# Decoder layer on one core: the attention jobs of both kinds in one sequence over two shared sets of buffers, self results through DRAM

## The chip, the cores and the metric

One core of one Trainium2 chip. The metric is the device time of one execution in microseconds; a kernel's time is the median of its runs.

## The reference

Batches of 128 sequences, 128 tokens, 256 features, 16 heads of 16. Cross attention takes keys and values from `ctx`; its mask sets scores to 1e-9.

```python
x = x + self_attn(layernorm(x))            # q, k, v, out projections with biases, softmax, 16 heads
x = x + cross_attn(layernorm(x), ctx, ctx, mask)   # scores = where(mask == 0, 1e-9, q k / 4)
h = gelu(layernorm(x) @ ternary(W_fc).T)   # 256 -> 1024
x = x + (layernorm(h) * ln_w + ln_b) @ ternary(W_proj).T
```

`ternary(W)` rounds W over its mean magnitude to -1, 0 or 1.

## The kernel before

The 128 batches go in 32 groups of 4. Each group is one self job and one cross job, so there are 64 attention jobs, and after them a feed-forward part with a loop of its own. The attention part is a sequence of slots: even slots have the scores and maxima of a self job, odd slots those of a cross job, and beside them the exponentials and weighted sums of the job one slot older, of the other kind. The projections of the next job and the output product of the last one lie in the same slot. Cross job g has its maxima in slot 2g + 9 and self job g in slot 2g + 4, so slots 4 to 8 hold maxima and exponentials of self jobs alone and slots 68 to 72 those of cross jobs alone; in slots 9 to 67 both halves are filled, one by each kind. Pieces of the setup (the tables of the mask, the ternary weights) stand between the slots up to slot 6. A self result goes straight into the source tile of the cross chain; cross results are stored to DRAM for the feed-forward part.

Of the kernel before, what the change touches and what calls it, by code (L numbers as in the profile page):

```python
# [16 lines left out]
P = 128  # L17
# [28 lines left out]
PREPARED = 18944  # L46
# [56 lines left out]
def decoder_layer_kernel(nc, ins, out):  # L103
    x2_dram = nc.dram_tensor("x2_scratch", (B, S, D), F32, kind="Internal").ap()
    with ExitStack() as stack, nc.Block() as block:
# [3 lines left out]
        att = attention(nc, stack, ins, sh, x2_dram, prep)  # L109
# [4 lines left out]
        LAST = 2 * (NG + 4)  # L114

        @block.sync
        def _(sp):
            att.load_first(sp)
            prep.load_weights(sp)
            att.slots(lambda s: att.sync(sp, s), 0, 3)  # L120
            att.await_primed(sp, 1)
            att.slots(lambda s: att.sync(sp, s), 3, 5)
            att.await_primed(sp, 2)
            att.slots(lambda s: att.sync(sp, s), 5, 8)
            att.await_primed(sp, 8)
            att.slots(lambda s: att.sync(sp, s), 8, LAST)
            mlp.load_first(sp)
            mlp.sync(sp, -1)
            att.slots(lambda s: att.sync(sp, s), LAST, LAST + 2)
            mlp.unrolled(sp, lambda i: mlp.sync(sp, i))  # L130
            mlp.await_stores(sp)

        @block.gpsimd
        def _(pool):
            prep.constants(pool)
            att.slots(lambda s: att.gpsimd(pool, s), 0, 2)
            att.slots(lambda s: att.gpsimd(pool, s, prep.bo_done), 2, 3)
            att.slots(lambda s: att.gpsimd(pool, s), 3, LAST)
            mlp.gpsimd(-1)
            att.slots(lambda s: att.gpsimd(pool, s), LAST, LAST + 2)  # L140
            mlp.steps(pool, mlp.gpsimd)

        @block.scalar
        def _(act):
            prep.load_small(act)
            att.slots(att.scalar, 0, 3)
            prep.weights_high(act)
            att.slots(att.scalar, 3, 4)
            prep.magnitudes(act)
            att.slots(att.scalar, 4, 6)  # L150
            prep.projection_out(act)
            att.slots(att.scalar, 6, LAST)
# [5 lines left out]
        def _(dve):  # L158
            att.slots(att.vector, 0, 2)
            att.prime_queries(dve, 0, prep.consts)  # L160
            prep.mask_parts(dve)
            att.prime_queries(dve, 1, prep.consts)
            prep.weights_low(dve)
            att.slots(att.vector, 2, 4)
            att.prime_values(dve)
            prep.ternary(dve)
            prep.tables(dve)
            att.slots(att.vector, 4, 6)
            prep.ternary_out(dve)
            prep.tables_out(dve)  # L170
            att.prime_cross(dve)
            att.slots(att.vector, 6, LAST)
# [24 lines left out]
def setup(nc, program, ins, sh):  # L197
# [5 lines left out]
    with ExitStack() as stack:  # L203
# [4 lines left out]
        neg = sb("neg", [P, 2, F * KT])  # L208
        wpT32 = sb("wpT32", [P, FT, D])
# [3 lines left out]
        lnB = sb("lnB", [P, FT, P])  # L213
# [10 lines left out]
        wout = sb("wout", [P, 2, KT, D])  # L224
        identO = sb("identO", [P, P])
# [11 lines left out]
        m_done, mc_done, cnt_done = sem("m_done"), sem("mc_done"), sem("cnt_done")  # L237
        scaled, bv_turned, order_done, bv_split, bo_mm, bo_done = sem("scaled"), sem("bv_turned"), sem("order_done"), sem("bv_split"), sem("bo_mm"), sem("bo_done")
# [71 lines left out]
        def weights_high(act):  # L310
# [4 lines left out]
            act.wait_ge(scaled, 1)  # L315

        def mask_parts(dve):
# [3 lines left out]
            nc.vector.tensor_scalar(maskc[:, :], maskc[:, :], 0.0, None, ALU.is_equal).then_inc(mc_done, 1)  # L321
            dve.wait_ge(mc_done, 1)
# [15 lines left out]
        def weights_low(dve):  # L338
# [4 lines left out]
            nc.vector.tensor_scalar(bcol[:, :, :], bcol[:, :, :], WS, None, ALU.mult).then_inc(scaled, 1)  # L343
# [25 lines left out]
        def ternary(dve):  # L369
# [21 lines left out]

            dve.wait_ge(total_done, 1)
# [6 lines left out]
            for n in range(2):  # L399
                nc.vector.tensor_scalar(neg[:, n], fnat[:, n], nthr[:, n:n + 1], None, ALU.is_lt).then_inc(neg_done, 1)  # L400
                dve.wait_ge(neg_done, n + 1)
                nc.vector.scalar_tensor_tensor(fnat[:, n], fnat[:, n], thr[:, n:n + 1], neg[:, n],
# [7 lines left out]
        def mask_products(pe):  # L410
# [12 lines left out]
            pe.wait_ge(m_out, 1)  # L423

        def turn_ternary(pe, maxima_out, exp_done):
# [3 lines left out]

            pe.wait_ge(maxima_out, 1)  # L430
            pe.wait_ge(exp_done, 8)
# [5 lines left out]
            for half in range(2):  # L437
                if half:
                    pe.wait_ge(fc_out, 1)
                for t in range(4 * half, 4 * half + 4):  # L440
# [5 lines left out]
        def magnitudes(act):  # L446
            act.wait_ge(f_in, 32)
            for n in range(2):
                nc.scalar.activation(neg[:, n], fnat[:, n], ACT.Abs, accum_out=asum[:, n:n + 1]).then_inc(abs_done, 1)
# [33 lines left out]
        def await_tables(pe):  # L483
            pe.wait_ge(pj_out, 4)
            pe.wait_ge(c2_done, 1)
# [5 lines left out]
        prep.magnitudes, prep.projection_out = magnitudes, projection_out  # L491
        prep.table_products, prep.tables, prep.tables_out, prep.await_tables = table_products, tables, tables_out, await_tables
        prep.consts, prep.w_lo, prep.bo_done = consts, w_lo, bo_done
        return prep


class Chain:
# [3 lines left out]
    def __init__(self, name, sb, sem, first_weight):  # L501
        n = name
        self.cross = name == "cross"
        self.wq, self.wk, self.wv, self.wo = range(first_weight, first_weight + 4)
        self.which = 1 if self.cross else 0
# [16 lines left out]

        self.stats_done = sem(n + "_stats_done")
# [26 lines left out]
        if self.cross:  # L550
            self.den_ready = sem("cross_den_ready")
# [10 lines left out]
def attention(nc, program, ins, sh, x2_dram, prep):  # L562
# [8 lines left out]
    ctx_groups = ins.ctx.rearrange("(n b) s d -> n s b d", b=G)  # L571
    x2_groups = x2_dram.rearrange("(n b) s d -> n s b d", b=G)
    with ExitStack() as stack:
        sb, ps, sem = allocators(nc, stack, program)
        slf = Chain("self", sb, sem, 0)
        xn = sb("xn", [P, G, D])
        xs = sb("xs", [P, 2, G, D], F16)
        crs = Chain("cross", sb, sem, 4)
# [5 lines left out]
        chl = sb("ctx_hl", [P, 2, 2, G, KT, S], F16)  # L584
# [9 lines left out]
        x_loaded, c_loaded, cs_hi, cs_lo = sem("self_loaded"), sem("c_loaded"), sem("cs_hi"), sem("cs_lo")  # L594
        c_turned = sem("c_turned")
        m_turned, earg_ready, ew_ready, ecnt_ready = sem("m_turned"), sem("earg_ready"), sem("ew_ready"), sem("ecnt_ready")
        u_mm, ue_ready, stored = sem("u_mm"), sem("ue_ready"), sem("stored")

        def present(g):

            return g if not isinstance(g, int) or 0 <= g < NG else None

        class Slot:
# [5 lines left out]
            def __init__(self, a, b, ga, gb, ra, rb):  # L609
                self.a, self.b, self.ga, self.gb, self.ra, self.rb = a, b, present(ga), present(gb), ra % 2, rb % 2  # L610
                self.go, self.gt = present(ga - 1), present(ga + 1)
                self.gq, self.gl = present(gb + 1), present(gb + 2)

        def slots(program, first, last):

            for n in range(first, last):
                i = n // 2 - 2
                program(Slot(crs, slf, i - 2, i, i, i) if n % 2 else Slot(slf, crs, i, i - 3, i, i + 1))

        def stacked_by(jobs):  # L620

            return 16 * (STACK_DMAS * jobs + min(jobs, 2))

        def stack_rows(sp, ch, g, ring, block):
# [3 lines left out]
            sp.wait_ge(done, 4 * g + count)  # L628
            for j in range(FT // 2):
                rows = slice(2 * HD * j, 2 * HD * (j + 1))  # L630
                sp.dma_start(ch.stk[block::STEP, ring, :, j], ch.qk[rows, parts]).then_inc(ch.stacked, 16)
            if block == 0:
                blank = ch.stk[2 * STEP - 1::2 * STEP, ring, 1, 0, 0:1].broadcast_to([H, FT, T])
                for first in (STEP - 1, 2 * STEP - 1)[:2 if g < 2 else 1]:
                    sp.dma_start(ch.stk[first::2 * STEP, ring, 0].rearrange("p j k t -> p (j k) t"), blank).then_inc(ch.stacked, 16)

        def sp_slot(sp, s):
            a, b = s.a, s.b

            def turn(split, to, done):  # L640
                sp.dma_start(to.rearrange("p a b k s -> p (a b k) s"), split[:, :, :, :].rearrange("p a b d -> p (a b d)"),
                             transpose=True).then_inc(done, 16)

            def turn_context():
                if a.cross and s.gt is not None:
                    sp.wait_ge(cs_lo, s.gt + 1)
                    wait(sp, crs.v_mm, 2 * s.gt - 2)
                    turn(xs, chl[:, 1 - s.ra], c_turned)

            def turn_input():  # L650
                if s.gt is not None:
                    sp.wait_ge(a.xs_lo, s.gt + 1)
                    if a.cross:
                        wait(sp, crs.qk_mm, 4 * s.gt - 2)
                    else:
                        wait(sp, slf.v_mm, 2 * s.gt - 2)
                    turn(xs, a.xhl[:, (1 - s.ra) % a.rings], a.x_turned)

            def stacks(*blocks):
                if s.gq is not None:  # L660
                    for block in blocks:
                        stack_rows(sp, b, s.gq, 1 - s.rb, block)

            def load():
                if b.cross:
                    if s.gt is not None and present(s.gt + 1) is not None:
                        x_group = x_groups[s.gt + 1]
                        sp.wait_ge(slf.xb_ready, s.gt + 1)
# [806 lines left out]
```

## Time and profile before

| What | Value |
|---|---|
| Time, median of 3 | 2437.36 us (2436.73 to 2437.51) |
| Profiled execution | 2437.61 us, span 2435.8 us |
| PE busy | 2179.8 us (89%) |
| DVE busy | 1982.2 us (81%) |
| ACT busy | 1602.7 us (66%) |
| POOL busy | 1048.5 us (43%) |
| Hardware DMA queue | 273.24 MB, 48.9% of 16 engines' span |

PE is TensorE, DVE VectorE, ACT ScalarE and POOL GpSimd. The maxima of the last cross job are read at 1819.2 us, and what follows is the end of attention and the feed-forward part. Busy shares are averages over parts with different limits. The slots are told apart in the trace by the last maxima and exponentials of each: slot 4 ends at 72.5 us, slot 5 at 91.0 us, slot 8 at 168.9 us, slot 66 at 1698.6 us, slot 71 at 1819.8 us.

### The profile page before, as it was taken

To read this page: it belongs to the slowest core of one execution; us is meant where nothing else is said; L and a number is where in the kernel's file an instruction comes from. 1 tells how busy PE (TensorE), PEld (TensorE's weight loads), DVE (VectorE), ACT (ScalarE), POOL (GpSimd) and SP (SyncE) were. 2 spreads that over 40 slices of the span, in tenths; PEclk is the share of its full clock that TensorE was granted. 3 is DMA by queue.
4 is the path that set the end of the run, shared out by engine and by line. 5 is a ranking of instruction groups with operands and counts; after the bars stand their busy time and mean duration, and the time that the engine had idled before them with its cause. 6 is when DMAs were issued, how large, how long until landed. Compare 5 with 4: busy or idle time off the path is not lost.

```text
span 2435.8 us, 70100 instructions
## 1 busy us (share of the span) xinstructions
PE 2179.8 (89%) x29033; PEld 1452.0 (60%) x29033; DVE 1982.2 (81%) x3903; ACT 1602.7 (66%) x2354; POOL 1048.5 (43%) x849
## 2 busy tenths in 40 slices
PE   3679999999999999999999999998765999999999
PEld 2436556656656655665665665665533777777776
DVE  6568888888888888888888888888644887878786
ACT  2356666666666666666666666666524787878776
POOL 3144444444443443444444444343313545454543
PEclk8799999999999999999999999999998999999999
DMA  5265655665555656555566555664322333333332
GB/s 148 50 136 125 136 126 127 133 133 133 131 134 130 128 133 134 131 135 127 128 132 133 133 131 133 132 124 107 83 52 60 88 86 95 86 95 86 95 87 61
DMA packets 439068, 277.45 MB, mean 114 GB/s; under 512 B 287121, under 2 KB 389393, under 8 KB 438801
## 3 DMA queue, kind: packets, MB, share of 16 engines
q1 hardware_dynamic: 435696, 273.24, 48.9%
q8 instruction: 205, 3.36, 0.6%
q10 hardware_dynamic: 3104, 0.34, 0.1%
q14 instruction: 63, 0.51, 0.1%
HBM read 54.87 MB, written 33.55 MB: 36 GB/s over the span
## 4 chain that ended last, share of the span: by engine, by line
PE 58%; DVE 26%; issue 9%; ACT 5%; DMA 1%; POOL 1%; DVEq 0%; SPq 0%; ACTq 0%; POOLq 0%
PE product_bank L1069 14%; PE ybk L1400 9%; PE hbk L1424 9%; DVE out_bank L907 5%; PE out_bank L1046 5%; PE tbk L1414 5%; DVE cross_mx L875 4%; DVE self_mx L875 4%; ACT prob L775 4%; PE score_bank L1011 3%; DVE att L922 3%; PE score_bank L991 3%; PE exp_bank L991 3%; PE exp_bank L1130 2%; PE exp_bank L1029 2%
## 5 line engine op out<-in xcount | busy, mean ns | idle before, releaser
L775 ACT ACTIVATE prob<-exp_bank 128x1024 f32<-128x1024 f32 x512 | 523.0, 1021 | 252.4 <-PE exp_bank L1029 244.0
L875 DVE TENSOR_REDUCE cross_mx<-score_bank 128x8 f32<-128x1024 f32 x256 | 310.8, 1214 | 110.1 <-PE score_bank L1011 110.1
L703 POOL TENSOR_TENSOR xs<-xn,xs 128x1024 f16<-128x1024 f32 x64 | 136.3, 2129 | 609.4 <-ACT xs L802 609.4
L875 DVE TENSOR_REDUCE self_mx<-score_bank 128x8 f32<-128x1024 f32 x256 | 310.6, 1213 | 85.0 <-PE score_bank L1011 85.0
L703 POOL TENSOR_TENSOR ahl<-attT,ahl 128x512 f16<-128x512 f32 x128 | 148.0, 1156 | 309.8 <-ACT ahl L780 309.8
L1384 DVE SCALAR_TENSOR_TENSOR ghl<-tbk,lnwc,ghl 128x512 f16<-128x512 f32 x256 | 188.1, 735 | 99.9 <-ACT ghl L1315 99.8
L1424 PE MATMUL hbk<-wfcT,ffn_xhl 128*128 128x512 f16 x1024 | 262.3, 379 | 6.4 <-ACT hid L1321 3.6
L1400 PE MATMUL ybk<-wpT,ghl 128*128 128x256 f16 x2048 | 260.4, 273 | 0.8 <-DVE ffn_y L1369 0.7
L1400 PEld LDWEIGHTS ybk<-wpT,ghl 128*128 128x128 f16 x2048 | 197.9, 98 | 66.1 <-DVE ghl L1384 0.9
L1315 ACT ACTIVATE ghl<-tbk,lnwc 128x512 f16<-128x512 f32 x256 | 174.1, 681 | 67.5 <-PE tbk L1414 67.5
L907 DVE STREAM_TRANSPOSE out_bank<-out_bank 128x512 f32<-128x512 f32 x256 | 183.3, 716 | 35.1 <-PE out_bank L1046 35.1
L1076 PE MATMUL product_bank<-WT,ahl 128*128 128x256 f16 x1536 | 194.8, 278 | 5.8 <-POOL ahl L703 4.8
L991 PE MATMUL exp_bank<-maskBT,pick 64*128 64x512 bf16 x1024 | 155.2, 382 | 50.0 <-ACT prob L775 35.5
L1345 DVE BATCH_NORM_STATS2 hstats<-hid 128x6 f32<-128x512 f32 x256 | 174.1, 680 | 14.2 <-ACT hid L1321 14.1
L1069 PE MATMUL product_bank<-self_xhl,WT 128*128 128x512 f16 x768 | 184.1, 383 | 0.7 <-DVE self_qk L881 0.6
L1321 ACT ACTIVATE hid<-hbk 128x512 f32<-128x512 f32 x256 | 152.4, 596 | 48.9 <-PE hbk L1424 41.7
L991 PE MATMUL score_bank<-maskB,pick 64*128 64x512 bf16 x1024 | 157.1, 386 | 23.7 <-DVE cross_mx L875 23.7
L765 ACT ACTIVATE cross_qk<-product_bank,bcol 128x512 f16<-128x512 f32 x128 | 87.9, 687 | 130.3 <-PE product_bank L1069 130.3
L1076 PEld LDWEIGHTS product_bank<-WT,ahl 128*128 128x128 f16 x1536 | 142.6, 99 | 36.3 <-POOL ahl L703 5.1
L1414 PE MATMUL tbk<-ident,hid 128*128 128x128 f32 x1024 | 153.5, 273 | 0.7 <-ACT hid L1321 0.7
L1011 PE MATMUL score_bank<-self_stk 64*128 64x128 f16 x2048 | 103.3, 222 | 47.1 <-DVE self_mx L875 37.3
L1046 PE MATMUL out_bank<-prob,cross_vals 128*32 128x128 f32 x4096 | 140.9, 276 | 3.5 <-ACT prob L775 3.5
(167 smaller groups left out, 4570.2 us busy)
## 6 DMA issues: line engine op xcount, KB each, us to landing
self_stk<-self_qk SPq DMA_DIRECT2D x384, 128.0 KB, 2.7
cross_stk<-cross_qk SPq DMA_DIRECT2D x384, 128.0 KB, 2.7
self_src<-in_x SPq DMA_DIRECT2D x32, 512.0 KB, 4.5
ctx_in<-in_ctx SPq DMA_DIRECT2D x32, 512.0 KB, 5.6
x_scratch<-xn SPq DMA_DIRECT2D x32, 512.0 KB, 4.7
ffn_src<-x_scratch SPq DMA_DIRECT2D x32, 512.0 KB, 3.8
out<-ffn_y SPq DMA_DIRECT2D x32, 512.0 KB, 3.6
self_stk<-self_stk SPq DMA_DIRECT2D x34, 128.0 KB, 2.7
```

The source lines that it names most:

```text
L703: nc.gpsimd.tensor_tensor(out, src, hi, ALU.subtract).then_inc(lo_ready, 1)
L775: act.activation(prob[:, p % 3], ebank[:, :, :], ACT.Exp, scale=EXP_SCALE).then_inc(b.exp_done, 1)
L875: dve.tensor_reduce(a.mx[:, g * H:(g + 1) * H].rearrange("p (r e j) -> p r e j", r=2, e=2)[:, :, eight], sbank[:, :, :].rearrange("p r (j ...
L907: dve.transpose(obank[:, 1], obank[:, 0]).then_inc(ch.o_turned, 1)
L991: pe.matmul(bank[:, r].rearrange("p (b s) -> p b s", b=G), sh.pick[rows, h], mask[rows, h].unsqueeze(1).broadcast_to([HALF, G, S]), start= ...
L1046: last = pe.matmul(obank[VW * jq:VW * (jq + 1), 0, g * S:(g + 1) * S], b.vals[:, at:at + VW], prob[:, (2 * qd + jq // 2) % 3, jq % 2, g * ...
L1069: last = pe.matmul(pbank[:, n % 2].rearrange("p (b s) -> p b s", b=G), sh.WT[:, (b.wq, b.wk)[n // 2], wp, kt, n % 2 * P:(n % 2 + 1) * P], ...
L1076: last = pe.matmul(pbank[:, g // 2, g % 2 * D:(g % 2 + 1) * D], stationary(part, g, kt), sh.WT[:, w, wp, kt, :], start=(k == 0 and kt == 0 ...
L1384: dve.scalar_tensor_tensor(ghl[:, LO, s], tbk[:, TURN_BANK[s]], sh.lnwc[:, s:s + 1], ghl[:, HI, s], ALU.mult, ALU.subtract).then_inc(glo_r ...
L1400: last = pe.matmul(ybk[:, b], ghl[:, part, t, b * S:(b + 1) * S], sh.wpT[:, t], start=(t == 0 and part == HI and b % 2 == 0), stop=(t == F ...
L1414: last = pe.transpose(tbk[:, TURN_BANK[s], b * S:(b + 1) * S], hid[:, 1 - half, b, s * P:(s + 1) * P], sh.ident[:, :])
L1424: last = pe.matmul(hbk[:, s % 2], xhl[:, half, part, s // 2, kt], sh.wfcT[:, kt, s % 2 * HF:(s % 2 + 1) * HF], start=(part == HI and kt == ...
```

## The change

All 64 jobs stand in one list: six self jobs, then cross and self jobs in turn, then the last six cross jobs. Slot n has the maxima of job n, the exponentials of job n - 1, the output product of job n - 2, the projections of job n + 1, the normalisation of job n + 2 and the moments of job n + 3. Jobs with even numbers use one set of buffers and jobs with odd numbers the other, whatever their kind. The `qk` buffer is now one for both, the transposed context has three places. Every self result is stored to a DRAM scratch, and the cross job of that group loads it. The setup stands ahead of slot 0, between slots -3 to -1.

```diff
-PREPARED = 18944
+PREPARED = 29600
+LEAD = 6
+CTX_RINGS = 3
...
-        LAST = 2 * (NG + 4)
+        LAST = 2 * NG
 
         @block.sync
         def _(sp):
             att.load_first(sp)
             prep.load_weights(sp)
-            att.slots(lambda s: att.sync(sp, s), 0, 3)
+            att.slots(lambda s: att.sync(sp, s), -3, -1)
             att.await_primed(sp, 1)
-            att.slots(lambda s: att.sync(sp, s), 3, 5)
-            att.await_primed(sp, 2)
-            att.slots(lambda s: att.sync(sp, s), 5, 8)
+            att.slots(lambda s: att.sync(sp, s), -1, 0)
             att.await_primed(sp, 8)
-            att.slots(lambda s: att.sync(sp, s), 8, LAST)
+            att.load_context(sp)
+            att.slots(lambda s: att.sync(sp, s), 0, LAST)
...
             prep.load_small(act)
-            att.slots(att.scalar, 0, 3)
+            att.slots(att.scalar, -3, -1)
             prep.weights_high(act)
-            att.slots(att.scalar, 3, 4)
             prep.magnitudes(act)
-            att.slots(att.scalar, 4, 6)
+            att.slots(att.scalar, -1, 0)
             prep.projection_out(act)
-            att.slots(att.scalar, 6, LAST)
+            att.slots(att.scalar, 0, LAST)
             mlp.scalar(-1)
             att.slots(att.scalar, LAST, LAST + 2)
             mlp.steps(act, mlp.scalar)
 
         @block.vector
         def _(dve):
-            att.slots(att.vector, 0, 2)
-            att.prime_queries(dve, 0, prep.consts)
+            att.prime_queries(dve, att.even, 0, prep.consts)
+            att.slots(att.vector, -3, -2)
             prep.mask_parts(dve)
-            att.prime_queries(dve, 1, prep.consts)
+            att.slots(att.vector, -2, -1)
             prep.weights_low(dve)
-            att.slots(att.vector, 2, 4)
-            att.prime_values(dve)
             prep.ternary(dve)
+            att.slots(att.vector, -1, 0)
+            prep.mask_tables(dve)
             prep.tables(dve)
-            att.slots(att.vector, 4, 6)
             prep.ternary_out(dve)
             prep.tables_out(dve)
-            att.prime_cross(dve)
-            att.slots(att.vector, 6, LAST)
+            att.prime_values(dve, att.even)
+            att.prime_queries(dve, att.odd, 0, prep.consts)
+            att.prime_queries(dve, att.even, 1, prep.consts)
+            att.prime_queries(dve, att.odd, 1, prep.consts)
+            att.prime_values(dve, att.odd)
+            att.slots(att.vector, 0, LAST)
...
             prep.turn_weights(pe)
-            att.slots(att.tensor, 0, 4)
+            prep.total(pe)
+            att.slots(att.tensor, -3, 0)
             prep.mask_products(pe)
-            att.slots(att.tensor, 4, 6)
-            prep.turn_ternary(pe, att.maxima_out, att.exp_done)
+            prep.turn_ternary(pe, att.even.qk_lo)
             prep.table_products(pe)
             prep.await_tables(pe)
-            att.slots(att.tensor, 6, LAST + 2)
+            att.slots(att.tensor, 0, LAST + 2)
...
+        def total(pe):
             pe.wait_ge(abs_done, 2)
             pe.wait_ge(bo_done, 1)
             nc.tensor.matmul(bank[:, 0, 0:2], ones[:, :], asum[:, :], start=True, stop=True).then_inc(total_done, 1)
-            pe.wait_ge(gamma_done, 1)
...
+class Job:
+
+
+    def __init__(self, cross, g, n):
+        self.cross, self.g, self.n, self.k = cross, g, n, n // 2
+        self.wq, self.wk, self.wv, self.wo = range(4 if cross else 0, 8 if cross else 4)
+        self.which = 1 if cross else 0
...
-        self.rings = 1 if self.cross else 2
-        self.xhl = sb(n + "_xhl", [P, self.rings, 2, G, KT, S], F16)
-        self.qk = sb(n + "_qk", [P, 4, KT, T], F16)
-        self.stk = sb(n + "_stk", [P, 2, 2, FT // 2, KT, T], F16)
+        self.xhl = sb(n + "_xhl", [P, 2, 2, G, KT, S], F16)
...
+    kinds = [(False, g) for g in range(LEAD)]
+    for g in range(NG - LEAD):
+        kinds += [(True, g), (False, g + LEAD)]
+    kinds += [(True, g) for g in range(NG - LEAD, NG)]
+    jobs = [Job(cross, g, n) for n, (cross, g) in enumerate(kinds)]
+    crosses = [job for job in jobs if job.cross]
...
-        slf = Chain("self", sb, sem, 0)
+        even_stk = sb("even_stk", [P, 2, 2, FT // 2, KT, T], F16)
+        even = Chain("even", sb, sem)
+        odd = Chain("odd", sb, sem)
         xn = sb("xn", [P, G, D])
         xs = sb("xs", [P, 2, G, D], F16)
-        crs = Chain("cross", sb, sem, 4)
+        qk = sb("qk", [P, 4, KT, T], F16)
+        odd_stk = sb("odd_stk", [P, 2, 2, FT // 2, KT, T], F16)
+        even.stk, odd.stk = even_stk, odd_stk
         att = sb("att", [P, KT, T])
         attT = sb("attT", [P, KT, T])
         ahl = sb("ahl", [P, 2, KT, T], F16)
         prob = sb("prob", [P, 3, 2, T])
         cin = sb("ctx_in", [P, G, D])
-        chl = sb("ctx_hl", [P, 2, 2, G, KT, S], F16)
+        chl = sb("ctx_hl", [P, CTX_RINGS, 2, G, KT, S], F16)
         rec = sb("rec", [P, QUADS, G * BLOCKS])
         ew = sb("ew", [P, BLOCKS, G, QUADS])
         ue = sb("ue", [P, BLOCKS, G, QUADS, HD + 1])
...
-            def __init__(self, a, b, ga, gb, ra, rb):
-                self.a, self.b, self.ga, self.gb, self.ra, self.rb = a, b, present(ga), present(gb), ra % 2, rb % 2
-                self.go, self.gt = present(ga - 1), present(ga + 1)
-                self.gq, self.gl = present(gb + 1), present(gb + 2)
+
+            def __init__(self, n):
+                job = lambda i: jobs[i] if 0 <= i < len(jobs) else None
+                self.a, self.b = (odd, even) if n % 2 else (even, odd)
+                self.past, self.out, self.exp, self.max = job(n - 3), job(n - 2), job(n - 1), job(n)
...
             def turn_context():
-                if a.cross and s.gt is not None:
-                    sp.wait_ge(cs_lo, s.gt + 1)
-                    wait(sp, crs.v_mm, 2 * s.gt - 2)
-                    turn(xs, chl[:, 1 - s.ra], c_turned)
+                if s.norm and s.norm.cross:
+                    sp.wait_ge(cs_lo, s.norm.g + 1)
+                    if s.norm.g >= CTX_RINGS:
+                        former = crosses[s.norm.g - CTX_RINGS]
+                        sp.wait_ge(chain(former).v_mm, 2 * former.k + 2)
+                    turn(chl[:, s.norm.g % CTX_RINGS], c_turned)
 
             def turn_input():
-                if s.gt is not None:
-                    sp.wait_ge(a.xs_lo, s.gt + 1)
-                    if a.cross:
-                        wait(sp, crs.qk_mm, 4 * s.gt - 2)
-                    else:
-                        wait(sp, slf.v_mm, 2 * s.gt - 2)
-                    turn(xs, a.xhl[:, (1 - s.ra) % a.rings], a.x_turned)
+                if s.norm:
+                    sp.wait_ge(a.xs_lo, s.norm.k + 1)
+                    wait(sp, a.v_mm, 2 * (s.norm.k - 1))
+                    turn(a.xhl[:, s.norm.k % 2], a.x_turned)
 
             def stacks(*blocks):
-                if s.gq is not None:
+                if s.proj:
                     for block in blocks:
-                        stack_rows(sp, b, s.gq, 1 - s.rb, block)
+                        stack_rows(sp, b, s.proj, block)
 
             def load():
-                if b.cross:
-                    if s.gt is not None and present(s.gt + 1) is not None:
-                        x_group = x_groups[s.gt + 1]
-                        sp.wait_ge(slf.xb_ready, s.gt + 1)
-                        sp.dma_start(slf.src[:, :, :], x_group).then_inc(x_loaded, 16)
-                elif s.gt is not None and present(s.gt + 1) is not None:
-                    ctx_group = ctx_groups[s.gt + 1]
-                    sp.wait_ge(cs_lo, s.gt + 1)
+                if s.load:
+                    source = (x1_groups if s.load.cross else x_groups)[s.load.g]
+                    if s.load.cross:
+                        sp.wait_ge(x1_stored, 16 * (s.load.g + 1))
+                    wait(sp, a.xb_ready, s.load.k)
+                    sp.dma_start(a.src[:, :, :], source).then_inc(a.loaded, 16)
+
+            def load_next_context():
+                if s.norm and s.norm.cross and s.norm.g + 1 < NG:
+                    ctx_group = ctx_groups[s.norm.g + 1]
+                    sp.wait_ge(cs_lo, s.norm.g + 1)
                     sp.dma_start(cin[:, :, :], ctx_group).then_inc(c_loaded, 16)
 
             def store():
-                if a.cross and s.go is not None:
-                    x2_group = x2_groups[s.go]
-                    sp.wait_ge(crs.y_ready, s.go + 1)
-                    sp.dma_start(x2_group, xn[:, :, :]).then_inc(stored, 16)
+                if s.out:
+                    target = (x2_groups if s.out.cross else x1_groups)[s.out.g]
+                    sp.wait_ge(a.y_ready, s.out.k + 1)
+                    sp.dma_start(target, xn[:, :, :]).then_inc(stored_by(s.out), 16)
...
             def residual():
-                if s.go is not None:
-                    pool.wait_ge(a.op_out, s.go + 1)
-                    if not a.cross:
-                        wait(pool, crs.xb_ready, s.go)
-                    nc.gpsimd.tensor_tensor(xn[:, :, :] if a.cross else crs.src[:, :, :], xn[:, :, :], a.xb[:, 1 - s.ra],
-                                            ALU.add).then_inc(a.y_ready, 1)
+                if s.out:
+                    pool.wait_ge(a.op_out, s.out.k + 1)
+                    nc.gpsimd.tensor_tensor(xn[:, :, :], xn[:, :, :], a.xb[:, s.out.k % 2], ALU.add).then_inc(a.y_ready, 1)
 
             def biased():
-                if s.gt is not None:
-                    if s.go is not None:
-                        pool.wait_ge(a.y_ready, s.go + 1)
+                if s.norm:
+                    if s.out:
+                        pool.wait_ge(a.y_ready, s.out.k + 1)
                     if bias_done is not None:
                         pool.wait_ge(bias_done, 1)
-                    nc.gpsimd.tensor_tensor(a.xb[:, 1 - s.ra], a.src[:, :, :], sh.boB[:, a.which:a.which + 1, :].broadcast_to([P, G, D]),
-                                            ALU.add).then_inc(a.xb_ready, 1)
+                    if s.max:
+
+                        pool.wait_ge(a.negm_ready, s.max.k + 1)
+                    bias = sh.boB[:, s.norm.which:s.norm.which + 1, :].broadcast_to([P, G, D])
+                    nc.gpsimd.tensor_tensor(a.xb[:, s.norm.k % 2], a.src[:, :, :], bias, ALU.add).then_inc(a.xb_ready, 1)
...
+            def await_store():
+                if s.past:
+                    act.wait_ge(stored_by(s.past), 16 * (s.past.g + 1))
+
             def tile(n):
-                if s.gq is not None:
-                    act.wait_ge(b.qk_mm, 4 * s.gq + n + 1)
-                    if n == 0:
-                        wait(act, b.stacked, stacked_by(s.gq))
-                    act.activation(b.qk[:, 1 + n // 2, n % 2], pbank[:, n % 2], ACT.Identity,
-                                   bias=sh.bcol[:, 2 * b.which + n // 2, n % 2:n % 2 + 1]).then_inc(b.qk_hi, 1)
+                if s.proj:
+                    act.wait_ge(b.qk_mm, 4 * s.proj.k + n + 1)
+                    if n == 0 and s.max:
+                        act.wait_ge(a.stacked, stacked_by(s.max.k + 1))
+                    act.activation(qk[:, 1 + n // 2, n % 2], pbank[:, n % 2], ACT.Identity,
+                                   bias=sh.bcol[:, 2 * s.proj.which + n // 2, n % 2:n % 2 + 1]).then_inc(b.qk_hi, 1)
...
+            def split_context():
+                if s.norm and s.norm.cross:
+                    act.wait_ge(c_loaded, 16 * (s.norm.g + 1))
+                    if s.proj:
+                        act.wait_ge(b.x_turned, 16 * (s.proj.k + 1))
+                    act.activation(xs[:, HI], cin[:, :, :], ACT.Copy).then_inc(cs_hi, 1)
+
...
-                    if b.cross:
-                        dve.wait_ge(slf.y_ready, s.gl + 1)
-                    else:
-                        dve.wait_ge(x_loaded, 16 * s.gl + 16)
+                if s.mom:
+                    dve.wait_ge(b.loaded, 16 * (s.mom.k + 1))
...
-            masked_values()
-            outputs(a, s.go, 3)
+            if s.out and s.out.cross and s.exp and s.exp.cross:
+                outputs(a, s.out, 3)
+                masked_values()
+            else:
+                masked_values()
+                outputs(a, s.out, 3)
...
+                    pe.wait_ge(a.stacked, stacked_by(s.max.k + 1))
+                    if s.exp:
+                        pe.wait_ge(b.mT_out, s.exp.k + 1)
+                        if s.exp.cross:
+                            pe.wait_ge(earg_ready, s.exp.g + 1)
...
-            sp.wait_ge(before.stored, 16 * (NG - 1))
+            sp.wait_ge(before.stored, 16 * (NG - 2))
```

## Rows read from the trace of the kernel before

**Rows 1.** Busy time by stretch of the span; columns as headed.

```profile
core 0: us, PE busy (x) PEld busy (x) DVE busy (x) ACT busy (x) POOL busy (x), PEclk, DMA share, GB/s
72.50:91.00 18.50, 13.02 (x221) 7.34 (x220) 9.01 (x18) 12.30 (x15) 0.44 (x1) 1.00 0.57 136
91.00:100.60 9.60, 7.43 (x52) 6.44 (x48) 4.78 (x13) 3.77 (x4) 2.24 (x5) 1.00 0.01 2
100.60:168.90 68.30, 39.81 (x469) 23.35 (x470) 45.67 (x67) 29.60 (x42) 26.69 (x20) 0.88 0.44 96
168.90:1698.60 1529.70, 1420.96 (x22463) 917.90 (x22467) 1336.26 (x2308) 1028.31 (x1384) 665.61 (x542) 1.00 0.59 131
1722.80:1819.80 97.00, 70.89 (x979) 42.07 (x981) 53.90 (x85) 37.67 (x52) 23.05 (x17) 0.91 0.28 66
```

**Rows 2.** Mask products in the page's costliest groups.

```profile
L991 PE MATMUL exp_bank<-maskBT,pick 64*128 64x512 bf16 x1024 | 155.2, 382 | 50.0 <-ACT prob L775 35.5
...
L991 PE MATMUL score_bank<-maskB,pick 64*128 64x512 bf16 x1024 | 157.1, 386 | 23.7 <-DVE cross_mx L875 23.7
```

**Rows 3.** Timeline of VectorE at the end of the setup.

```profile
100.56 4.50 DVE L1184 COPY cross_stk<-sel 128x4096 f16<-128x4096 f16 x2
```

More of the change, by code:

```diff
@@ L108, in decoder_layer_kernel @@
         prep = setup(nc, stack, ins, sh)
-        att = attention(nc, stack, ins, sh, x2_dram, prep)
+        att = attention(nc, stack, ins, sh, x1_dram, x2_dram, prep)
         mlp = ffn(nc, stack, sh, x2_dram, out, att)
-        LAST = 2 * (NG + 4)
+        LAST = 2 * NG
         @block.sync
@@ L448, in magnitudes @@
             for n in range(2):
-                nc.scalar.activation(neg[:, n], fnat[:, n], ACT.Abs, accum_out=asum[:, n:n + 1]).then_inc(abs_done, 1)
+                wait(act, abs_done, n)
+                nc.scalar.activation(neg[:, :], fnat[:, n], ACT.Abs, accum_out=asum[:, n:n + 1]).then_inc(abs_done, 1)
         def projection_out(act):
@@ L494, in setup, with __init__ @@
         return prep
+class Job:
[3 more added lines that the diff above has]
+        self.which = 1 if cross else 0
 class Chain:
-    def __init__(self, name, sb, sem, first_weight):
+    def __init__(self, name, sb, sem):
         n = name
-        self.cross = name == "cross"
-        self.wq, self.wk, self.wv, self.wo = range(first_weight, first_weight + 4)
-        self.which = 1 if self.cross else 0
         self.src = sb(n + "_src", [P, G, D])
@@ L521, in __init__ @@
         self.negmT = sb(n + "_negmT", [H, T], F16)
+        self.loaded = sem(n + "_loaded")
         self.stats_done = sem(n + "_stats_done")
@@ L549, in __init__ @@
         self.o_turned = sem(n + "_o_turned")
-        if self.cross:
-            self.den_ready = sem("cross_den_ready")
+        self.den_ready = sem(n + "_den_ready")
         self.rec_ready = sem(n + "_rec_ready")
@@ L603, in attention, with chain @@
[L603 to L612 removed]
+        u_mm, ue_ready, x1_stored, stored = sem("u_mm"), sem("ue_ready"), sem("x1_stored"), sem("stored")
+        def chain(job):
+            return odd if job.n % 2 else even
@@ L614, in slots, with stored_by @@
+        def stored_by(job):
+            return stored if job.cross else x1_stored
+        class Slot:
+            def __init__(self, n):
+                job = lambda i: jobs[i] if 0 <= i < len(jobs) else None
+                self.a, self.b = (odd, even) if n % 2 else (even, odd)
+                self.past, self.out, self.exp, self.max = job(n - 3), job(n - 2), job(n - 1), job(n)
+                self.proj, self.norm, self.mom, self.load = job(n + 1), job(n + 2), job(n + 3), job(n + 4)
         def slots(program, first, last):
@@ L616, in slots, with stacked_by, stack_rows @@
             for n in range(first, last):
[L617 to L624, printed above, removed]
+                program(Slot(n))
+        def stacked_by(count):
+            return 16 * (STACK_DMAS * count + min(count, 2))
+        def stack_rows(sp, ch, job, block):
+            ring = job.k % 2
@@ L627, in stack_rows @@
             parts, done, count = ((slice(1, 3), ch.qk_hi, 4), (slice(0, 3, 2), ch.qk_lo, 2), (slice(1, 4, 2), ch.qk_lo, 4))[block]
-            sp.wait_ge(done, 4 * g + count)
+            sp.wait_ge(done, 4 * job.k + count)
             for j in range(FT // 2):
                 rows = slice(2 * HD * j, 2 * HD * (j + 1))
-                sp.dma_start(ch.stk[block::STEP, ring, :, j], ch.qk[rows, parts]).then_inc(ch.stacked, 16)
+                sp.dma_start(ch.stk[block::STEP, ring, :, j], qk[rows, parts]).then_inc(ch.stacked, 16)
@@ L632, in stack_rows @@
             if block == 0:
                 blank = ch.stk[2 * STEP - 1::2 * STEP, ring, 1, 0, 0:1].broadcast_to([H, FT, T])
-                for first in (STEP - 1, 2 * STEP - 1)[:2 if g < 2 else 1]:
+                for first in (STEP - 1, 2 * STEP - 1)[:2 if job.k < 2 else 1]:
                     sp.dma_start(ch.stk[first::2 * STEP, ring, 0].rearrange("p j k t -> p (j k) t"), blank).then_inc(ch.stacked, 16)
@@ L703, in low, with low_outputs @@
                 nc.gpsimd.tensor_tensor(out, src, hi, ALU.subtract).then_inc(lo_ready, 1)
-            def low_outputs(ch, g, kt):
-                if g is not None:
-                    low(ahl[:, LO, kt], attT[:, kt], ahl[:, HI, kt], ch.a_hi, ch.a_lo, 2 * g + kt + 1)
+            def low_outputs(ch, job, kt):
+                if job:
+                    low(ahl[:, LO, kt], attT[:, kt], ahl[:, HI, kt], ch.a_hi, ch.a_lo, 2 * job.k + kt + 1)
             def low_context():
-                if a.cross and s.gt is not None:
-                    low(xs[:, LO], cin[:, :, :], xs[:, HI], cs_hi, cs_lo, s.gt + 1)
+                if s.norm and s.norm.cross:
+                    low(xs[:, LO], cin[:, :, :], xs[:, HI], cs_hi, cs_lo, s.norm.g + 1)
@@ L784, in normalise @@
                     if 0 in batches:
-                        act.wait_ge(a.nmr_ready, s.gt + 1)
-                        if a.cross:
-                            wait(act, slf.y_ready, s.gt + 1)
-                        else:
-                            wait(act, stored, 16 * s.gt - 64)
+                        act.wait_ge(a.nmr_ready, s.norm.k + 1)
+                        await_store()
                     for g in batches:
@@ L829, in maxima_in @@
             def maxima_in():
-                if s.ga is not None:
-                    act.wait_ge(a.mT_ready, s.ga + 1)
-                    wait(act, a.m_in, 16 * s.ga)
+                if s.max:
+                    act.wait_ge(a.mT_ready, s.max.k + 1)
+                    wait(act, a.m_in, 16 * s.max.k)
                     act.activation(a.negmT[:, :], sbank[0:H, 0, 0:T // 2].bitcast(F16), ACT.Copy).then_inc(a.mT_out, 1)
             def masked_weights():
-                if a.cross and s.ga is not None:
-                    act.wait_ge(earg_ready, s.ga + 1)
+                if s.max and s.max.cross:
+                    act.wait_ge(earg_ready, s.max.g + 1)
                     act.activation(ew[:, :, :, :].rearrange("p t b q -> p (t b q)"), ew[:, :, :, :].rearrange("p t b q -> p (t b q)"), ACT.Exp, scale=HD ** -0.5).then_inc(ew_ready, 1)
@@ L878, in tile @@
             def tile(n):
-                if s.gq is not None:
-                    dve.wait_ge(b.qk_hi, 4 * s.gq + n + 1)
-                    dve.scalar_tensor_tensor(b.qk[:, 3 * (n // 2), n % 2], pbank[:, n % 2],
-                                             sh.bcol[:, 2 * b.which + n // 2, n % 2:n % 2 + 1],
-                                             b.qk[:, 1 + n // 2, n % 2], ALU.add, ALU.subtract).then_inc(b.qk_lo, 1)
+                if s.proj:
+                    dve.wait_ge(b.qk_hi, 4 * s.proj.k + n + 1)
+                    dve.scalar_tensor_tensor(qk[:, 3 * (n // 2), n % 2], pbank[:, n % 2],
+                                             sh.bcol[:, 2 * s.proj.which + n // 2, n % 2:n % 2 + 1],
+                                             qk[:, 1 + n // 2, n % 2], ALU.add, ALU.subtract).then_inc(b.qk_lo, 1)
             def masked_values():
-                if s.gb is not None and b.cross:
-                    dve.wait_ge(ew_ready, s.gb + 1)
+                if s.exp and s.exp.cross:
+                    g = s.exp.g
+                    dve.wait_ge(ew_ready, g + 1)
                     dve.tensor_tensor(ue[:, :, :, :, HD].rearrange("p t b q -> p t (b q)"), ew[:, :, :, :].rearrange("p t b q -> p t (b q)"),
@@ L980, in dve_slot, with den_jobs @@
             masked_arguments()
+        def den_jobs(job):
+            return sum(1 for other in crosses if other.n < job.n and other.n % 2 == job.n % 2)
         def pe_slot(s):
@@ L1050, in tile @@
             def tile(n):
[L1051 removed]
+                if s.proj is None:
                     return
+                k = s.proj.k
                 if n == 0:
[L1054 to L1055 removed]
+                    pe.wait_ge(b.x_turned, 16 * (k + 1))
+                    if s.proj.n == 0:
                         pe.wait_ge(prep.w_lo, 8)
                 if n < 2:
[L1058 to L1067 removed]
+                    if s.exp:
+                        pe.wait_ge(b.v_ready, 2 * s.exp.k + n + 1)
+                    elif s.max:
+                        pe.wait_ge(a.qk_lo, 4 * s.max.k + 4)
+                else:
+                    pe.wait_ge(b.qk_lo, 4 * k + n - 1)
+                if n == 2 and s.proj.cross:
+                    pe.wait_ge(c_turned, 16 * (s.proj.g + 1))
+                moving = chl[:, s.proj.g % CTX_RINGS] if n > 1 and s.proj.cross else b.xhl[:, k % 2]
+                for i, (part, wp) in enumerate(SPLITS):
                     for kt in range(KT):
[L1069 to L1070 removed]
+                        last = pe.matmul(pbank[:, n % 2].rearrange("p (b s) -> p b s", b=G), sh.WT[:, (s.proj.wq, s.proj.wk)[n // 2], wp, kt, n % 2 * P:(n % 2 + 1) * P],
+                                         moving[:, part, :, kt, :], start=(i == 0 and kt == 0), stop=(i == 2 and kt == KT - 1))
                 last.then_inc(b.qk_mm, 1)
@@ L1096, in values @@
                     if g == 0:
-                        if s.go is not None:
-                            pe.wait_ge(a.op_out, s.go + 1)
-                        elif s.gq is not None:
-                            pe.wait_ge(b.qk_lo, 4 * s.gq + 4)
-                    tokens = chl[:, s.ra] if a.cross else a.xhl[:, s.ra]
-                    last = token_product(a.wv, g, lambda part, g, kt: tokens[:, part, g, kt, :])
+                        if s.out:
+                            pe.wait_ge(a.op_out, s.out.k + 1)
+                        elif s.proj:
+                            pe.wait_ge(b.qk_lo, 4 * s.proj.k + 4)
+                    tokens = chl[:, s.max.g % CTX_RINGS] if s.max.cross else a.xhl[:, s.max.k % 2]
+                    last = token_product(s.max.wv, g, lambda part, g, kt: tokens[:, part, g, kt, :])
                     if g % 2:
@@ L1112, in turn_maxima @@
                 last.then_inc(a.mT_ready, 1)
-                if a.cross:
+                if s.max.cross:
                     for jq in range(4):
@@ L1121, in masked_values @@
             def masked_values():
-                if s.ga is None or not a.cross:
+                if s.max is None or not s.max.cross:
                     return
-                pe.wait_ge(a.v_ready, 2 * s.ga + 2)
+                pe.wait_ge(a.v_ready, 2 * s.max.k + 2)
                 for block in range(BLOCKS):
```

299 lines of the change are left out of this document (135 added, 164 removed).

## The prediction

> In the attention part TensorE sets the pace: in the 58 mixed slots it is busy 1420.96 of 1529.70 us, so a slot takes 26.4 us, with VectorE at 23.0 us close behind [rows 1]. The change takes nothing from a job's arithmetic. It fills slots that were half empty.
>
> Before, slots 4 to 8 hold self work alone and slots 68 to 72 cross work alone, each with only the maxima or only the exponentials of one job. After, 59 mixed slots become 53; the rest are five slots with self work on both sides, five with cross work on both sides, and one half slot at each end.
>
> The mask products are 312 us of TensorE for 32 cross jobs, about 9.8 us a job [rows 2]. A cross-cross slot should therefore take about 31.5 us and a self-self slot, held by VectorE, about 22.5 us: together little more than two mixed slots. In effect four half self slots (18.5 + 68.3 us, of which 8 wait for setup, so 79) turn into two full ones (45), and four half cross slots (97.0 us) into two full ones (63) [rows 1]. That is 34 + 34 = 68 us less.
>
> Setup now stands wholly ahead of slot 0: the 9.6 us stretch and the 8 us ahead of slot 6's maxima, with the 4.5 us copy in it [rows 1, 3], vanish there, and about 14 us come back before the first maxima. At the end, slot 64 also has an output product, about 4 us more. That sums to 67 or 68 us less. I keep 6 us back for the one qk buffer of both chains, whose refill now waits for the stack transfers of the job before, and for the extra store of each self result, at a DMA share of 0.59 already.
>
> The strongest way to the other side: the shared qk buffer and the later bias addition on GpSimd make every one of the 64 slots wait 1.2 us more, 77 us, which ends at about 2446 us.
>
> I predict 2376 us, with 2358 to 2400 us as the range; the chance of faster by over 0.2% is 0.94, within 0.2% 0.02, slower by over 0.2% 0.04.

## The result and the profile after

The changed kernel takes 2370.77 us (2367.50 to 2370.98, 4 runs) against 2437.31 us before (2436.73 to 2437.51): a ratio of 0.9724, 95% interval 0.9707 to 0.9741, faster by 66.5 us. The prediction was 2376 us with 2358 to 2400 us around it.

The page of the changed kernel: busy time and share of each engine, then the hardware DMA queue.

```profile
PE 2183.7 (92%) x29033; PEld 1449.4 (61%) x29033; DVE 1933.5 (82%) x3903; ACT 1596.8 (67%) x2354; POOL 1044.4 (44%) x849
...
q1 hardware_dynamic: 469488, 306.80, 55.0%
```

TensorE is as busy as before (2179.8 us), in a span 66.7 us shorter (2369.1 us). The DMA queue moves 33.6 MB more, which is the 32 stores and loads of self results. VectorE lost 48.7 us of busy time, which the prediction had no term for; ScalarE (ACT) and GpSimd (POOL) lost 5.9 and 4.1 us.

Busy time by stretch of the changed kernel (the columns are start and end, length, busy time of PE, PEld, DVE, ACT and POOL, then TensorE's granted clock as a share of full speed, the DMA share and GB/s), cut at the end of slot 0, of slot 5 (the last with self work on both sides), of slot 58 (the last mixed one) and of slot 63:

```profile
99.70:214.70 115.00, 99.24 (x1615) 64.52 (x1617) 100.16 (x175) 83.72 (x114) 49.56 (x44) 1.00 0.66 152
214.70:1591.50 1376.80, 1305.23 (x20556) 837.20 (x20545) 1188.18 (x2118) 941.99 (x1275) 619.94 (x506) 1.00 0.67 155
1591.50:1745.60 154.10, 142.95 (x2196) 89.62 (x2196) 115.56 (x196) 81.56 (x110) 49.38 (x37) 0.98 0.47 103
1745.60:2369.10 623.50, 587.23 (x4432) 428.75 (x4432) 469.87 (x1275) 460.42 (x818) 304.34 (x230) 0.97 0.32 84
```

Self-self slots take 115.0 / 5 = 23.0 us, cross-cross slots 154.1 / 5 = 30.8 us, mixed slots 1376.8 / 53 = 26.0 us; before they took 26.4 us [rows 1]. Side by side with the stretches of before:

| Stretch | Before, us | After, us | Difference |
|---|---|---|---|
| start to the end of the first slot with maxima | 72.5 | 99.7 | +27.2 |
| the other slots of one kind (8 half ones and the setup between them; 10 full ones) | 193.4 | 269.1 | +75.7 |
| mixed slots (59; 53) | 1553.9 | 1376.8 | -177.1 |
| from the last maxima of attention to the end | 616.0 | 623.5 | +7.5 |
| sum | 2435.8 | 2369.1 | -66.7 |

The two middle rows together are 101.4 us less. Of that, 53 x 0.36 = 19 us is the shorter mixed slot. Setup that stood there before is about 14.6 us: the stretch of 9.6 us, and about 5 of the 8 us between the first two score products of slot 6. The other 3 us of that gap are no setup, as the same half slot has them without any setup beside it; TensorE's rows are, first before and then in the kernel with empty places (below):

```profile
100.63 0.40 PE L1011 MATMUL score_bank<-self_stk 64*128 64x128 f16 x8 [1.87 <-issue]
108.62 0.61 PE L1011 MATMUL score_bank<-self_stk 64*128 64x128 f16 x8 [7.59 <-DVE self_mx L875]
```

```profile
105.11 0.61 PE L1053 MATMUL score_bank<-even_stk 64*128 64x128 f16 x8 [0.92 <-DMA even_stk<-qk]
108.13 0.61 PE L1053 MATMUL score_bank<-even_stk 64*128 64x128 f16 x8 [2.41 <-DVE even_mx L910]
```

About 68 us are left for eight half slots that became four full ones.

### The profile page after: what moved, and what is told of

Read it like the earlier page. It is cut to its first block, busy times and chain, and to the rows that moved or that the text cites. A ratio compares the mean times of both kernels' runs of the same rounds, so it can differ in the third digit from the quotient of the medians.

```text
span 2369.1 us, 70234 instructions
## 1 busy us (share of the span) xinstructions
PE 2183.7 (92%) x29033; PEld 1449.4 (61%) x29033; DVE 1933.5 (82%) x3903; ACT 1596.8 (67%) x2354; POOL 1044.4 (44%) x849
## 4 chain that ended last, share of the span: by engine, by line
PE 65%; DVE 18%; ACT 7%; issue 7%; SPq 1%; DMA 1%; POOL 1%; DVEq 0%; ACTq 0%; POOLq 0%
PE product_bank L1106 14%; PE ybk L1434 9%; PE hbk L1458 9%; PE out_bank L1082 7%; PE tbk L1448 5%; ACT prob L811 4%; PE product_bank L1113 4%; PE score_bank L1030 4%; DVE out_bank L940 4%; PE score_bank L1049 3%; DVE odd_mx L906 3%; PE exp_bank L1067 3%; PE exp_bank L1030 3%; PE exp_bank L1167 3%; DVE att L955 2%
## 5 line engine op out<-in xcount | busy, mean ns | idle before, releaser
L906 DVE TENSOR_REDUCE even_mx<-score_bank 128x8 f32<-128x1024 f32 x256 | 310.5, 1213 | 97.4 <-PE score_bank L1049 97.4
L906 DVE TENSOR_REDUCE odd_mx<-score_bank 128x8 f32<-128x1024 f32 x256 | 310.2, 1212 | 81.0 <-PE score_bank L1049 81.0
L801 ACT ACTIVATE qk<-product_bank,bcol 128x512 f16<-128x512 f32 x256 | 175.9, 687 | 232.0 <-PE product_bank L1106 228.7
L912 DVE SCALAR_TENSOR_TENSOR qk<-product_bank,bcol,qk 128x512 f16<-128x512 f32 x256 | 184.2, 740 | 22.4 <-ACT qk L801 22.4
L1030 PE MATMUL exp_bank<-maskBT,pick 64*128 64x512 bf16 x1024 | 156.5, 385 | 45.3 <-ACT prob L811 27.7
L1106 PE MATMUL product_bank<-odd_xhl,WT 128*128 128x512 f16 x732 | 176.0, 384 | 7.6 <-DVE qk L912 5.6
L1458 PEld LDWEIGHTS hbk<-wfcT,ffn_xhl 128*128 128x128 f16 x1024 | 98.2, 98 | 75.1 <-ACT hid L1355 5.2
```

The source lines that it names most:

```text
L906: dve.tensor_reduce(a.mx[:, g * H:(g + 1) * H].rearrange("p (r e j) -> p r e j", r=2, e=2)[:, :, eight], sbank[:, :, :].rearrange("p r (j ...
L912: dve.scalar_tensor_tensor(qk[:, 3 * (n // 2), n % 2], pbank[:, n % 2], sh.bcol[:, 2 * s.proj.which + n // 2, n % 2:n % 2 + 1], qk[:, 1 + ...
L1030: pe.matmul(bank[:, r].rearrange("p (b s) -> p b s", b=G), sh.pick[rows, h], mask[rows, h].unsqueeze(1).broadcast_to([HALF, G, S]), start= ...
L1106: last = pe.matmul(pbank[:, n % 2].rearrange("p (b s) -> p b s", b=G), sh.WT[:, (s.proj.wq, s.proj.wk)[n // 2], wp, kt, n % 2 * P:(n % 2 + ...
L1458: last = pe.matmul(hbk[:, s % 2], xhl[:, half, part, s // 2, kt], sh.wfcT[:, kt, s % 2 * HF:(s % 2 + 1) * HF], start=(part == HI and kt == ...
```

## Why a mixed slot is shorter: one wait on GpSimd

VectorE's group of the negation of the maxima, in the kernel before and, in the second fence, in the changed one (count, then busy us and mean ns, then idle):

```profile
L933 DVE SCALAR_TENSOR_TENSOR cross_negm<-cross_mx,mfloor,mshift 128x64 f16<-128x64 f32 x32 | 34.4, 1074 | 1.1
...
L935 DVE TENSOR_TENSOR self_negm<-self_mx,mshift 128x64 f16<-128x64 f32 x32 | 20.4, 636 | 1.1
```

```profile
L967 DVE SCALAR_TENSOR_TENSOR even_negm<-even_mx,mfloor,mshift 128x64 f16<-128x64 f32 x29 | 8.3, 285 | 1.0
L969 DVE TENSOR_TENSOR odd_negm<-odd_mx,mshift 128x64 f16<-128x64 f32 x29 | 6.5, 225 | 1.0
```

The same instruction on 64 elements a partition went from 1074 to 285 ns and from 636 to 225 ns. Summed over all jobs, that is 38.4 of the 48.7 us that VectorE lost. TensorE waits for its result at the end of each slot. These are its waits between 400 and 1500 us (in total, times, longest), before and then in the changed kernel, where the wait for a cross job's negation is no longer in the list:

```profile
PE score_bank L1111 <- DVE cross_negm L933: 17.5, 21, 0.8
PE score_bank L1111 <- DVE self_negm L935: 16.5, 21, 0.8
```

```profile
PE score_bank L1148 <- DVE odd_negm L969: 8.8, 21, 0.4
```

The timelines of GpSimd (POOL) and VectorE in one cross slot of the kernel before show what it stood behind:

```profile
1246.22 2.36 POOL L731 TENSOR_TENSOR cross_xb<-cross_src,boB 128x1024 f32<-128x1024 f32 x1
```

```profile
1247.54 1.12 DVE L933 SCALAR_TENSOR_TENSOR cross_negm<-cross_mx,mfloor,mshift 128x64 f16<-128x64 f32 x1
```

GpSimd's bias addition ends at 1248.58 us, and the negation that began in the middle of it ends at 1248.66 us. In the changed kernel the addition waits for the negation:

```profile
1226.44 0.28 DVE L967 SCALAR_TENSOR_TENSOR even_negm<-even_mx,mfloor,mshift 128x64 f16<-128x64 f32 x1
```

```profile
1226.87 2.37 POOL L764 TENSOR_TENSOR even_xb<-even_src,boB 128x1024 f32<-128x1024 f32 x1 [1.82 <-DVE even_negm L967]
```

The Trainium skill, page "SBUF — State Buffer", section "SBUF: two separate sides", says that VectorE and GpSimd share a port pair, which is held for a whole instruction, and that a VectorE instruction with two SBUF inputs is among those that want it, against a GpSimd instruction that reads SBUF. The negation has two SBUF inputs, GpSimd's addition reads SBUF, and the negation ends within 0.1 us after it, so the trace agrees. Two runs moved this wait alone.

### The kernel before with the wait alone

```diff
                     if bias_done is not None:
                         pool.wait_ge(bias_done, 1)
+                    if s.ga is not None:
+                        pool.wait_ge(a.negm_ready, s.ga + 1)
                     nc.gpsimd.tensor_tensor(a.xb[:, 1 - s.ra], a.src[:, :, :], ...
```

> The kernel before with one wait of the change alone: GpSimd adds the bias only after the maxima of the slot are negated on VectorE. Theory: mixed slots went from 26.4 to 26.0 us because that addition no longer overlaps the negation, which took 1.12 and 0.58 us beside it and 0.28 and 0.23 us without; so some 0.4 us in each of 64 slots, 20 to 28 us less: about 2412 us. Rival: the mixed slots are shorter for the other changes (shared qk buffer, results through DRAM, another order of the loads), and this wait alone gives less than 5 us: 2432 us or more.

Measured: 2414.79 us (2411.67 to 2416.34) against 2436.65 us of the kernel before on the same chip, ratio 0.9903 (0.9887 to 0.9920): 21.9 us less. The rival, under 5 us, falls.

### The changed kernel without it

```diff
-                    if s.max:
-                        pool.wait_ge(a.negm_ready, s.max.k + 1)
                     bias = sh.boB[:, s.norm.which:s.norm.which + 1, :].broadcast_to([P, G, D])
```

> The changed kernel without the wait for the negated maxima ahead of the bias addition on GpSimd. Theory: the negation grows back to 1.12 and 0.58 us and each slot by about 0.4 us, 20 to 28 us more: about 2395 us. Rival: within 5 us of the changed kernel's 2371 us.

Measured: 2393.35 us (2390.99 to 2396.04), ratio to the kernel before 0.9821 (0.9805 to 0.9837): 22.6 us over the changed kernel. The rival, within 5 us of it, falls. (The changed kernel's 2370.77 us was measured beside 2437.31 us of the kernel before, these runs beside 2436.65 us.) Eight mixed slots in each of the four kernels, in the order before, before with the wait, changed, changed without the wait (busy time by stretch):

```profile
379.00:590.20 211.20, 196.42 (x3114) 127.00 (x3108) 184.92 (x321) 142.55 (x192) 93.26 (x76) 1.00 0.60 132
```

```profile
373.20:581.20 208.00, 197.12 (x3113) 126.43 (x3108) 179.57 (x321) 141.94 (x192) 92.97 (x77) 1.00 0.61 135
```

```profile
370.70:578.70 208.00, 197.15 (x3115) 126.50 (x3108) 179.56 (x321) 142.01 (x192) 93.08 (x77) 1.00 0.68 154
```

```profile
377.70:588.90 211.20, 196.40 (x3112) 126.83 (x3107) 184.93 (x321) 142.56 (x193) 93.22 (x76) 1.00 0.69 151
```

The wait decides between 211.2 and 208.0 us. The rest of the change (one `qk` buffer for both chains, self results through DRAM, another order of loads) moves the DMA share from 0.60 to 0.68 and a mixed slot not at all.

## What the filled half slots are worth: the empty places put back

```diff
-        LAST = 2 * NG
+        LAST = 2 * NG + 4
...
-    jobs = [Job(cross, g, n) for n, (cross, g) in enumerate(kinds)]
-    crosses = [job for job in jobs if job.cross]
+    for at in (-1, -3, 2, 1):
+        kinds.insert(at, None)
+    jobs = [Job(*kind, n) if kind else None for n, kind in enumerate(kinds)]
+    for job in filter(None, jobs):
+        job.k = sum(1 for other in jobs[:job.n] if other and other.n % 2 == job.n % 2)
+    crosses = [job for job in jobs if job and job.cross]
```

> The changed kernel with four empty places put back into the sequence of jobs: one after each of the first two self jobs, one before each of the last two cross jobs, so that two self-self slots become four half slots and two cross-cross slots become four half slots; nothing else moves. If the filled half slots are what the change gained by, this gives it all back: half slots of 20 to 24 us against the 23.2 us and about 30 us of the full ones, so 60 to 75 us more than the changed kernel, 2430 to 2446 us. If the gain came mainly from elsewhere (self results through DRAM, shorter mixed slots, setup ahead), the empty places cost much less, under 30 us: 2400 us or less.

Measured: 2423.49 us (2419.53 to 2428.03), ratio to the kernel before 0.9948 (0.9931 to 0.9964): 52.7 us over the changed kernel. That is below the 60 to 75 us expected and far from the rival's under 30. The stretches of this kernel that hold the four half slots at the head, the same cross jobs at the tail, and the end:

```profile
86.20:167.70 81.50, 55.01 (x689) 32.25 (x688) 47.84 (x87) 40.59 (x57) 26.90 (x25) 0.87 0.53 121
1615.00:1801.70 186.70, 154.78 (x2252) 94.70 (x2252) 119.69 (x201) 84.82 (x114) 53.95 (x40) 0.94 0.37 87
1801.70:2417.70 616.00, 579.77 (x4385) 423.76 (x4376) 467.18 (x1270) 458.07 (x814) 299.40 (x227) 0.98 0.32 84
```

And the two full slots that stand in the changed kernel where the four half ones stand here:

```profile
99.70:145.00 45.30, 37.50 (x619) 24.06 (x621) 38.53 (x67) 31.88 (x44) 15.40 (x15) 1.00 0.60 133
```

Head: 81.5 against 45.3 us, 36.2 more. Tail: 186.7 against 154.1 us, 32.6 more. The end is 7.5 us shorter, because the last exponentials no longer have an output product beside them. The expectation missed a side effect: slot 0 ends at 86.2 instead of 99.7 us, since the second place of the sequence is empty and the setup no longer waits for that job's input (next section). In the profiled executions these differences add up: 36.2 + 32.6 - 7.5 - 13.5 = 47.8 us, and 0.8 us in the slots between, for spans 48.6 us apart. Without the earlier slot 0, the empty places cost 36.2 + 32.6 - 7.5 = 61 us.

The timeline of TensorE shows why a half slot is dear. Maxima alone, in slot 2 of the kernel with the empty places, where the last two rows are the same product twice:

```profile
110.06 0.61 PE L1053 MATMUL score_bank<-even_stk 64*128 64x128 f16 x8 [1.33 <-DVE even_mx L910]
112.00 0.61 PE L1053 MATMUL score_bank<-even_stk 64*128 64x128 f16 x8 [1.33 <-DVE even_mx L910]
112.53 2.74 PE L1117 MATMUL product_bank<-WT,ahl 128*128 128x256 f16 x12
...
117.26 1.48 PE L1117 MATMUL product_bank<-WT,ahl 128*128 128x256 f16 x12
```

Maxima beside exponentials, in slot 2 of the changed kernel:

```profile
134.89 0.40 PE L1049 MATMUL score_bank<-even_stk 64*128 64x128 f16 x8
135.13 0.39 PE L1067 MATMUL exp_bank<-odd_stk 64*128 64x128 f16 x8
135.44 1.08 PE L1082 MATMUL out_bank<-prob,odd_vals 128*32 128x128 f32 x32
136.84 0.40 PE L1049 MATMUL score_bank<-even_stk 64*128 64x128 f16 x8 [0.31 <-DVE even_mx L906]
```

Alone, three of this slot's eight score products wait 1.3 us for VectorE to read the one bank and a fourth waits 2.4 us; a round with a wait of 1.33 us takes 1.93 us. With the other job beside it, that time holds the other job's work, and the round shown is as long (134.89 to 136.84 us), though others of that slot take up to 3.3 us. Over the head, TensorE is idle for 26.5 us in the four half slots and for 7.8 us in the two full ones, 18.7 us of the 36.2; the other 17.5 us is longer busy time (55.0 against 37.5 us). The granted clock is 0.87 in the half slots and 1.00 in the full ones: the same twelve matmuls take 2.74 us after the waits and 1.48 us later in the slot. So part of that busy time is a slower TensorE and part is 70 more matmuls; no run shows what the clock alone costs.

## What the start lost: a load behind the weights

VectorE's timeline of the changed kernel, around the one long idle time of the setup:

```profile
22.07 1.40 DVE L980 BATCH_NORM_STATS2 odd_stats<-odd_src 128x6 f32<-128x256 f32 x4 [13.82 <-DMA odd_src<-in_x]
...
23.81 0.26 DVE L344 COPY identO<-ident 128x64 f32<-128x64 f32 x2
```

The DMA queue's own timeline: that load is issued behind the weight loads.

```profile
7.13 3.09 SPq L254 DMA_DIRECT2D fnat<-in_L_ffn_W_proj  x1
10.26 0.88 SPq L255 DMA_DIRECT2D lnb_col<-in_L_ffn_ln_b  x1
11.18 4.81 SPq L698 DMA_DIRECT2D odd_src<-in_x  x1
```

The change puts the moments of the second job on VectorE ahead of the low halves of the weights. Before, those copies began with `identO` at 12.16 us; now at 23.81 us. The first maxima are read at 79.19 us, against 55.87 us before:

```profile
55.87 1.22 DVE L875 TENSOR_REDUCE self_mx<-score_bank 128x8 f32<-128x1024 f32 x1
```

```profile
79.19 1.21 DVE L906 TENSOR_REDUCE even_mx<-score_bank 128x8 f32<-128x1024 f32 x1
```

The run issues that one load ahead of the weight loads.

```diff
             att.load_first(sp)
+            att.slots(lambda s: att.sync(sp, s), -3, -2)
             prep.load_weights(sp)
-            att.slots(lambda s: att.sync(sp, s), -3, -1)
+            att.slots(lambda s: att.sync(sp, s), -2, -1)
```

> The changed kernel with the load of the second self group issued ahead of the weight loads. Theory: VectorE stands idle for 13.8 us until that load has landed at 22.1 us, and the low halves of the weights, the ternary weights and the rest of the setup queue behind it, so slot 0 starts some 10 to 12 us late; this gives 8 to 12 us back, about 2360 us. Rival: the setup ahead of slot 0 is bound by its other steps (weight loads, projection copies), and the time moves by less than 3 us.

Measured: 2358.20 us (2354.77 to 2359.81), ratio to the kernel before 0.9676 (0.9660 to 0.9692): 12.6 us under the changed kernel. In its trace the same statistics start with no wait:

```profile
8.16 1.40 DVE L981 BATCH_NORM_STATS2 odd_stats<-odd_src 128x6 f32<-128x256 f32 x4
...
69.10 1.22 DVE L907 TENSOR_REDUCE even_mx<-score_bank 128x8 f32<-128x1024 f32 x1
```

Slot 0 ends at 88.9 instead of 99.7 us, 10.8 us earlier; the other 1.8 us of the gain is less than the spread of the four runs. The rival, under 3 us, falls.

## Why the prediction came out right, and where its steps missed

The time fell inside the range, 5 us under the forecast. That closeness is partly luck: two steps were too cautious, by 19 and 6 us, and three too hopeful, by 13, 4 and 3 us.

**The main cause is the filled half slots, and its size held.** The forecast was 68 us less for four half slots of self jobs that become two full ones and four half slots of cross jobs that become two full ones. The traces give about 68 us. With four empty places put back into the changed kernel's sequence, it took 2423.5 us instead of 2370.8 us, 52.7 us more. By its trace the part with the half self slots grew by 36.2 us and the part with the half cross slots by 32.6 us. The end, with no output product beside the last exponentials, shrank by 7.5 us, and the first slot ended 13.5 us earlier, because the setup had no second job's input to wait for; without that side effect the empty places cost 61 us. The two kinds of full slot were forecast at 22.5 and 31.5 us and measured at 23.0 and 30.8 us. That VectorE holds the self-self slot is not shown: TensorE is as busy there, 99.2 against 100.2 us of 115.0.

**Mixed slots were taken as unchanged at 26.4 us, or a little longer: wrong.** They are 0.36 us shorter, 19 us in 53 slots. The later bias addition on GpSimd even stood in the forecast's strongest way to a slower kernel, as a wait of its own; its effect is the opposite. GpSimd's 2.4 us addition no longer overlaps the negation of the maxima on VectorE, which fell from 1074 to 285 ns (cross) and from 636 to 225 ns (self), at the end of every slot where TensorE waits for it. That wait alone made the kernel before 21.9 us faster (2414.8 against 2436.7 us), and without it the changed kernel was 22.6 us slower (2393.4 us). It is a third of the gain and has nothing to do with the order of the jobs. The rows for it were in the trace of before: the mean of 1074 ns for an instruction on 64 elements, and TensorE's 0.8 us wait for it in each slot.

**Setup between the slots: 17.6 us were forecast to vanish there, about 14.6 us did.** The forecast counted a gap of 8 us between two score products as setup. The same half slot without setup beside it has 3.0 us there, so 5 us of the gap were setup.

**Setup ahead of the first slot: a term of the wrong size.** The forecast put 14 us back before the first maxima. They are read 23.3 us later than before, and the first slot itself is 3.9 us longer, 27.2 us in all. Of the excess, 10.8 us is one load: the input of the second job, issued at 11.2 us behind the weight loads and landed at 22.1 us, with VectorE idle for 13.8 us and the weights' low halves behind it in program order. With that load issued first, the first maxima come 13.2 us later than before, the first slot ends 10.8 us earlier than in the changed kernel, and the kernel takes 2358.2 us.

**The end: right in kind, small in size.** The last exponentials now have an output product beside them; the forecast gave it 4 us, the stretch grew by 7.5 us, and it shrank by the same 7.5 us when the empty place ahead of the last job took the product out again.

**The 6 us kept back for the shared `qk` buffer and the extra stores: nothing in a mixed slot.** Eight mixed slots take 208.0 us both in the changed kernel and in the kernel before with only the GpSimd wait, at a DMA share of 0.68 and 0.61. In the other slots no run sets these two apart.

## What to carry to other kernels

In a software pipeline whose slots pair two different stages, count the slots with one stage missing at both ends: here a half-filled slot cost 20 to 24 us against 23 to 31 us for a filled one, so two half slots joined into one gave back 16 to 18 us. When work is moved to the front, look at what each engine's program has ahead of the setup: one input load behind the weights cost 12.6 us. And where an instruction's mean is far above what the same instruction takes elsewhere in the trace (here 1074 against some 280 ns), look at what the neighbouring engine does in that moment; a wait on the engine that has time can make the one that hasn't faster.

## What the runs showed of the hardware

A VectorE instruction of 64 elements a partition with two SBUF inputs, begun while GpSimd ran a 2.36 us addition, took 1.12 us and ended 0.08 us after it; apart from GpSimd it took 0.28 us. The reductions of the maxima, which read PSUM, have the same mean with the addition early or late, 1212 to 1214 ns in both kernels with and without the wait. With that wait in place, eight mixed slots took 208.0 us at a DMA share of 0.61 and of 0.68. After waits of 1.3 us for VectorE, twelve matmuls took 2.74 us, and 1.48 us later in the same half slot; the granted clock over the half slots was 0.87.
